# A recurrent layer with a mixture of experts: final loads in the last expert step with rings of eight, and W2 in eight indirect loads a step

## The edit

The indirect loads of W2 are cut in two: eight of 128 x 4096 elements a step, each issued when its own eighth of the weights has been used, instead of four of 128 x 8192; the weights lie in DRAM accordingly. W_out is requested after 8 of the 32 groups of the last step's first product, four tiles of x after 16, four tiles of s after 32, and four more tiles of x and s behind the last store of results. In the final stage x, s and the gathered rows have rings of eight buffers instead of four, and the first of the two scaled terms of the weighted sum moves from VectorE to ScalarE.

```diff
-    w2d = din("w2d", (NE * 4 * 128, 8192))
+    w2d = din("w2d", (NE * 8 * 128, 4096))
-    xe = [sb("xe%d" % i, (128, D), F32, H1 + 16384 + 4096 * i) for i in range(4)]
-    se = [sb("se%d" % i, (128, D), BF16, H1 + 32768 + 2048 * i) for i in range(4)]
+    xe = [sb("xe%d" % i, (128, D), F32, H1 + 16384 + 4096 * i) for i in range(NX)]
+    se = [sb("se%d" % i, (128, D), BF16, H1 + 49152 + 2048 * i) for i in range(NX)]
...
-    mt1 = sb("mt1", (128, D), F32, H2 + 16384)
+    yg1 = [sb("yg1%d" % i, (128, D), BF16, H2 + 2048 * i) for i in range(8)]
+    yg2 = [sb("yg2%d" % i, (128, D), BF16, H2 + 16384 + 2048 * i) for i in range(8)]
+    mt1 = [sb("mt1%d" % i, (128, D), F32, H2 + 32768 + 4096 * i) for i in range(2)]
...
# SyncE
+            def end_x(n):
+                e.dma_start(out=xe[n % NX], in_=x_own[n * 128:(n + 1) * 128, :]).then_inc(s_x[n % NX], 16)
+
+            def end_s(n):
+                e.dma_start(out=se[n % NX], in_=s_scr[n * 128:(n + 1) * 128, :]).then_inc(s_se[n % NX], 16)
+
+            e.wait_ge(p_w1, 32 * (NS - 1) + 16)
+            for n in range(4):
+                end_x(n)
+            e.wait_ge(s_sst, 16 * NT)
             e.wait_ge(p_w1, 32 * NS)
-            for tau in range(2):
-                e.dma_start(out=xe[tau], in_=x_own[tau * 128:(tau + 1) * 128, :]).then_inc(s_xe[tau], 16)
-                e.wait_ge(s_sst, 16 * NT)
-                e.dma_start(out=se[tau], in_=s_scr[tau * 128:(tau + 1) * 128, :]).then_inc(s_se[tau], 16)
+            for n in range(4):
+                end_s(n)
...
             e.dma_start(out=y_scr[(NS - 1) * 512:NS * 512, :].rearrange("(b p) d -> p b d", p=128),
                         in_=ytm).then_inc(s_yst, 16)
+            for n in range(4, NX):
+                end_x(n)
+                end_s(n)
             for tau in range(NT):
-                n = tau + 2
-                if n < NT:
-                    if n >= 4:
-                        e.wait_ge(v_o, n - 3)
-                    e.dma_start(out=xe[n % 4], in_=x_own[n * 128:(n + 1) * 128, :]).then_inc(s_xe[n % 4], 16)
-                    e.dma_start(out=se[n % 4], in_=s_scr[n * 128:(n + 1) * 128, :]).then_inc(s_se[n % 4], 16)
                 e.wait_ge(v_o, tau + 1)
                 e.dma_start(out=y_out[tau * 128:(tau + 1) * 128, :], in_=ob[tau % 2]
                             ).then_inc(s_out[tau % 2], 16)
+                if tau + NX < NT:
+                    end_x(tau + NX)
+                    end_s(tau + NX)
...
# GpSimd
-                for d in range(4):
-                    e.wait_ge(p_w2, 8 * i + 2 * d + 2)
-                    e.indirect_dma_start(w2h[:, 2 * d:2 * d + 2].rearrange("p a k f -> p (a k f)"), None, w2d,
+                for d in range(8):
+                    e.wait_ge(p_w2, 8 * i + d + 1)
+                    e.indirect_dma_start(w2h[:, d].rearrange("p k f -> p (k f)"), None, w2d,
                                          bass.IndirectOffsetOnAxis(ap=widx[:, i, d:d + 1], axis=0),
-                                         bounds_check=last_w, oob_is_err=False).then_inc(s_w2n[d], 16)
-            e.wait_ge(p_w1, 32 * NS)
+                                         bounds_check=last_w, oob_is_err=False).then_inc(s_w2[d], 16)
+            e.wait_ge(p_w1, 32 * (NS - 1) + 8)
             e.dma_start(out=wout_t, in_=w_outd).then_inc(s_wout, 16)
+            e.wait_ge(s_sst, 16 * NT)
             e.dma_start(out=boutb, in_=b_out_d).then_inc(s_bout, 16)
...
             for tau in range(NT):
-                if tau >= 4:
-                    e.wait_ge(v_moe, tau - 3)
-                e.indirect_dma_start(yg1[tau % 4], None, y_scr,
+                if tau >= 8:
+                    e.wait_ge(a_m1, tau - 7)
+                e.indirect_dma_start(yg1[tau % 8], None, y_scr,
...
# TensorE
-                    if i == 0:
-                        e.wait_ge(s_w2[d], 16)
-                    elif d % 2 == 0:
-                        e.wait_ge(s_w2n[d // 2], 16 * i)
+                    e.wait_ge(s_w2[d], 16 * (i + 1))
...
# ScalarE
+            def first_share(tau):
+                e.wait_ge(s_g[tau % 8], 32 * (tau // 8 + 1))
+                if tau >= 2:
+                    e.wait_ge(v_moe, tau - 1)
+                e.activation(mt1[tau % 2], yg1[tau % 8], AF.Copy, scale=rw1[:, tau:tau + 1]).then_inc(a_m1, 1)
+
+            first_share(0)
+            first_share(1)
             for tau in range(NT + 1):
                 if tau < NT:
...
                     e.activation(moeT[tau % 2], bank_bf(6 + tau % 2), AF.Copy).then_inc(a_mt, 1)
+                if tau + 2 < NT:
+                    first_share(tau + 2)
...
# VectorE
             def combine(tau):
-                b = tau % 4
-                e.wait_ge(s_g1[b], 16 * (tau // 4 + 1))
-                if tau > 0:
-                    e.wait_ge(v_moe, tau)
-                e.tensor_scalar(mt1, yg1[b], rw1[:, tau:tau + 1], None, ALU.mult).then_inc(v_mt1, 1)
-                e.wait_ge(s_g2[b], 16 * (tau // 4 + 1))
+                e.wait_ge(a_m1, tau + 1)
                 if tau >= 2:
                     e.wait_ge(p_mt, tau - 1)
-                e.wait_ge(v_mt1, tau + 1)
-                e.scalar_tensor_tensor(moe[tau % 2], yg2[b], rw2[:, tau:tau + 1], mt1,
+                e.scalar_tensor_tensor(moe[tau % 2], yg2[tau % 8], rw2[:, tau:tau + 1], mt1[tau % 2],
                                        ALU.mult, ALU.add).then_inc(v_moe, 1)
```

More of the change, by code:

```diff
@@ L43 @@
                ("negdup", 1), ("rev8", NE), ("iota8", NE), ("bgate", NE), ("pcol", 1),
-               ("pcol1", 1), ("tau2", 2 * NT), ("iota15", NS), ("pc128", 4), ("tri8", NE * NE),
+               ("pcol1", 1), ("tau2", 2 * NT), ("iota15", NS), ("pc128", 8), ("tri8", NE * NE),
                ("b2pm", NE * 8), ("b1pm", NE * 32)):
@@ L193, in build_nc @@
     total = rtab("total", (128, 1))
+    hii = rtab("hii", (128, 2, NT), I32)
     exi, sel_r, sel_s, nfull, chg, wrow, wrow1 = [rtab(n, (128, NS)) for n in (
@@ L206, in build_nc @@
     steps = rres("steps", (128, NS), I32)
-    widx = rres("widx", (128, NS, 4), I32)
+    widx = rres("widx", (128, NS, 8), I32)
     widx1 = rres("widx1", (128, NS, 2), I32)
     tok = rres("tok", (128, NB), I32)
-    hii = rres("hii", (128, 2, NT), I32)
     rw1, rw2 = rres("rw1", (128, NT)), rres("rw2", (128, NT))
@@ L224, in build_nc @@
     wout_t = sb("wout_t", (128, 8, D), BF16, H1)
-    xe = [sb("xe%d" % i, (128, D), F32, H1 + 16384 + 4096 * i) for i in range(4)]
-    se = [sb("se%d" % i, (128, D), BF16, H1 + 32768 + 2048 * i) for i in range(4)]
[L227 to L231, removed]
-    mt1 = sb("mt1", (128, D), F32, H2 + 16384)
-    moe = [sb("moe%d" % i, (128, D), BF16, H2 + 20480 + 2048 * i) for i in range(2)]
-    moeT = [sb("moeT%d" % i, (128, D), BF16, H2 + 24576 + 2048 * i) for i in range(2)]
+    xe = [sb("xe%d" % i, (128, D), F32, H1 + 16384 + 4096 * i) for i in range(NX)]
+    se = [sb("se%d" % i, (128, D), BF16, H1 + 49152 + 2048 * i) for i in range(NX)]
+    boutb = sb("boutb", (1, D), BF16, LOW + 16384)
+    yg1 = [sb("yg1%d" % i, (128, D), BF16, H2 + 2048 * i) for i in range(8)]
+    yg2 = [sb("yg2%d" % i, (128, D), BF16, H2 + 16384 + 2048 * i) for i in range(8)]
+    mt1 = [sb("mt1%d" % i, (128, D), F32, H2 + 32768 + 4096 * i) for i in range(2)]
+    moe = [sb("moe%d" % i, (128, D), BF16, H2 + 40960 + 2048 * i) for i in range(2)]
+    moeT = [sb("moeT%d" % i, (128, D), BF16, H2 + 45056 + 2048 * i) for i in range(2)]
+    ob = [sb("ob%d" % i, (128, D), F32, H2 + 49152 + 4096 * i) for i in range(2)]
+    gsl = [sb("gsl%d" % i, (128, D), BF16, H2 + 57344 + 2048 * i) for i in range(2)]
     off = [LOW + 44224]
@@ L306, in build_nc @@
         s_w1n = [sem("s_w1n%d" % i) for i in range(2)]
-        s_w2n = [sem("s_w2n%d" % i) for i in range(4)]
         s_sst = sem("s_sst")
@@ L310, in build_nc @@
         s_wout, s_bout = sem("s_wout"), sem("s_bout")
[L311 to L314, removed]
+        s_se = [sem("s_se%d" % i) for i in range(NX)]
+        s_g = [sem("s_g%d" % i) for i in range(8)]
         s_out = [sem("s_out%d" % i) for i in range(2)]
@@ L327, in build_nc @@
             "a_af", "a_c0h", "a_ch", "a_yt", "a_s", "a_edl")]
-        a_w1, a_w2, a_tr, a_mt, a_sg = [sem(n) for n in ("a_w1", "a_w2", "a_tr", "a_mt", "a_sg")]
+        a_w1, a_w2, a_tr, a_mt, a_sg, a_m1 = [sem(n) for n in (
+            "a_w1", "a_w2", "a_tr", "a_mt", "a_sg", "a_m1")]
         v_dec, v_zero, v_zarg, v_lt, v_plo, v_pz, v_em, v_elo = [sem(n) for n in (
@@ L336, in build_nc @@
         v_y, v_ybs, v_yag, v_t1, v_t2, v_y2 = [sem(n) for n in ("v_y", "v_ybs", "v_yag", "v_t1", "v_t2", "v_y2")]
-        v_w1, v_w2, v_tr, v_mt1, v_moe, v_gs, v_o = [sem(n) for n in (
-            "v_w1", "v_w2", "v_tr", "v_mt1", "v_moe", "v_gs", "v_o")]
+        v_w1, v_w2, v_tr, v_moe, v_gs, v_o = [sem(n) for n in (
+            "v_w1", "v_w2", "v_tr", "v_moe", "v_gs", "v_o")]
         q_eps, q_rs, q_mu, q_nm = [sem(n) for n in ("q_eps", "q_rs", "q_mu", "q_nm")]
```

(44 more changed lines are left out.)

## What the kernel has to compute

```python
xn = _layernorm(x)                                     # x: 2 x 8192 x 1024
s = recurrent(xn)      # q, v, gate projections, decayed prefix sum, norm, Wo
t = xn @ W_in + b_in
probs = softmax(t @ W_gate + b_gate)                   # 8 experts
route = top-2 of probs, normalised
mid = relu(einsum('nd,edh->neh', t, W1) + b1)          # 1024 -> 4096
eout = einsum('neh,ehd->ned', mid, W2) + b2            # 4096 -> 1024
moe_out = einsum('ne,ned->nd', route, eout)
out = x + s * silu(moe_out @ W_out + b_out)
```

## Baseline

| what | us |
|---|---|
| median of 3 runs | 1663.55 (1657.47 to 1723.62) |
| the profiled execution, its own time | 1663.65 |
| span of its slowest core (core 1) | 1661.8 |
| spans of the 8 cores | 1627.4 to 1661.8 |
| TensorE busy | 1502.0 (90% of the span) |
| VectorE busy | 590.9 |
| ScalarE busy | 494.3 |
| GpSimd busy | 285.3 |
| indirect and other GpSimd loads | 163.65 MB |
| chain of waits, PE share | 79% |
| chain of waits, DMA share | 8% |

### Profiler output for the unedited kernel

One profiled execution on the slowest core, in us unless ns is written; L12 is line 12 of the kernel. 1 busy time (PEld: TensorE's weight loads), 2 busy tenths in 40 slices (PEclk: granted clock), 3 DMA queues, 4 the chain that ended last, 5 costly groups with the idle time before them and its releaser, 6 DMA issues.

```text
span 1661.8 us, 26270 instructions; the slowest of 8 cores (1627.4 to 1661.8 us)
## 1 busy us (share of the span) xinstructions
PE 1502.0 (90%) x11663; PEld 797.9 (48%) x11678; DVE 590.9 (36%) x901; ACT 494.3 (30%) x603; POOL 285.3 (17%) x390
## 2 busy tenths in 40 slices
PE   3998999997899999699999699989999989987487
PEld 1554445543644545544445454464444464447233
DVE  3866578553420211421121321142011142125367
ACT  4876633333420111421110321142111042125233
POOL 2433211222200100300100210030010030011440
PEclk9999999999699999699999689979999969985699
DMA  9999903573469889748979819946988960003797
GB/s 236 278 270 283 209 21 71 98 144 77 102 127 163 167 152 166 153 115 153 166 148 165 178 41 157 179 133 126 158 173 140 168 150 26 1 26 78 192 314 229
DMA packets 55600, 246.42 MB, mean 148 GB/s; under 512 B 13502, under 2 KB 13758, under 8 KB 47552
## 3 DMA queue, kind: packets, MB, share of 16 engines
q0 software_dynamic: 25968, 163.65, 54.9%
q1 hardware_dynamic: 26928, 76.16, 13.5%
q10 hardware_dynamic: 2592, 4.94, 0.8%
HBM read 601.22 MB, written 32.51 MB: 381 GB/s over the span
## 4 chain that ended last, share of the span: by engine, by line
PE 79%; DMA 8%; DVE 4%; issue 3%; ACT 2%; POOL 2%; another core or an unknown queue 1%; SPq 0%; DVEq 0%; ACTq 0%; POOLq 0%
PE ps_all L832 29%; PE ps_all L809 27%; PE ps_all L561 16%; PE ps_all L554 4%; DMA hg<-h_scr,tok 3%; DVE mid L1332 2%; DMA xst<-x_pre 2%; PE ps_all L777 1%; DMA xst<-x_own 1%; DMA w1h<-w1d 1%; ACT xnp L885 1%; DVE ob L1371 1%; DVE moe L1362 1%; POOL hg L483 1%
## 5 line engine op out<-in xcount | busy, mean ns | idle before, releaser
L809 PE MATMUL ps_all<-hgT,w1h 128*128 128x0 bf16 x3840 | 515.3, 283 | 23.8 <-issue 10.2
L832 PE MATMUL ps_all<-mid,w2h 128*128 128x0 bf16 x3840 | 495.0, 280 | 17.5 <-issue 13.7
L809 PEld LDWEIGHTS ps_all<-hgT,w1h 128*128 128x128 bf16 x3840 | 260.4, 101 | 264.6 <-issue 23.5
L832 PEld LDWEIGHTS ps_all<-mid,w2h 128*128 128x128 bf16 x3840 | 253.1, 101 | 243.3 <-issue 17.6
L1332 DVE TENSOR_SCALAR mid<-ps_all,b1s 128x512 bf16<-128x512 f32 x240 | 173.6, 748 | 397.3 <-PE ps_all L809 345.6
L998 ACT ACTIVATE mid<-ps_all,b1s 128x512 bf16<-128x512 f32 x240 | 159.3, 687 | 426.7 <-PE ps_all L809 402.9
L1340 DVE TENSOR_SCALAR yT<-ps_all,b2s 128x512 bf16<-128x512 f32 x60 | 45.1, 751 | 467.1 <-PE ps_all L832 467.1
L1006 ACT ACTIVATE yT<-ps_all,b2s 128x512 bf16<-128x512 f32 x60 | 41.2, 687 | 421.2 <-PE ps_all L832 421.2
L528 POOL DMA_INDIRECT w2h<-w2d,widx x56 | 55.3, 988 | 476.0 <-PE ps_all L832 476.0
L523 POOL DMA_INDIRECT w1h<-w1d,widx x28 | 27.8, 993 | 468.5 <-PE ps_all L809 468.5
L1039 DVE BATCH_NORM_STATS2 bst<-xst 128x6 f32<-128x512 f32 x128 | 81.0, 675 | 36.9 <-DMA xst<-x_pre 19.9
(11 more groups left out here) (188 smaller groups left out, 1090.0 us busy)
## 6 DMA issues: line engine op xcount, KB each, us to landing
xst<-x_pre SPq DMA_DIRECT2D x48, 512.0 KB, 11.4
y_scr<-ytm SPq DMA_DIRECT2D x15, 1024.0 KB
xst<-x_own SPq DMA_DIRECT2D x16, 512.0 KB, 9.2
w1h<-w1d POOLq DMA_DIRECT2D x8, 1024.0 KB, 15.3
w2h<-w2d POOLq DMA_DIRECT2D x8, 1024.0 KB, 11.4
xe<-x_own SPq DMA_DIRECT2D x16, 512.0 KB
y_out<-ob SPq DMA_DIRECT2D x16, 512.0 KB
h_scr<-hb ACTq DMA_DIRECT2D x16, 256.0 KB, 8.4
```

Of the source, the lines that this page charges most:

```text
L809: ins = e.matmul(bank(4 + f % 4).shape_from_register(sr), w1h[:, f // 4, kc, (f % 4) * 128:(f % 4 + 1) * 128], hgT[:, kc, :].shape_from_re ...
L832: ins = e.matmul(bank(d % 2).shape_from_register(sr), w2h[:, d, fc, :], mid[:, fc, :].shape_from_register(sr), start=(fc == 0), stop=(fc = ...
```

## On the chip

Slower: a run takes 1.4% more time than it did.

The changed kernel takes 1682.13 us (median of 5) against 1660.27 us: 1.0139 times the kernel before, 95% interval 1.0119 to 1.016, about 22 us slower. The profiled execution took 1678.52 us.

What follows compares the result with a forecast made beforehand. It took DMA to set the pace at expert changes, and TensorE to become the last stage's limit, with DMA limiting the gain. 1663.5 - 14 (last stage) - 2 (split) = 1647 us, range 1630 to 1664.

Steps and rivals of the forecast that it cites:

- 14 us gained in the final stage: Last stage, 16 tiles: TensorE becomes the limit, so 14 of its 16 us of waiting go.
- 2 us at the expert changes: End of an expert's last step: splitting the W2 loads gains 2 us, although earlier requests join a DMA backlog.
- the additional GpSimd issues: Expert changes: extra GpSimd issues count against the split's 2 us gain; no size given.
- idle time of VectorE's doing: Last stage: of TensorE's 16 us waiting, 11.9 us is for the combined tile, a wait that comes from VectorE.
- 0.75 us a tile: Last stage: VectorE loses its 0.75 us product to ScalarE and waits less ahead of L1371, where 25.3 us went.
- 86 us of transfers: Last stage: 26.3 MB remaining at 305 GB/s take 86 us, which still fits, with no room to spare.
- the DMA engines set the pace there: Expert changes: DMA engines, not request order, limit the stretch requesting W2 pairs, busy 1.00 at 161 GB/s.
- The way in which it could end slower: Early loads delay the last step, sixteen gathers and eight loads the first tile: about 20 us against 8 gained, 1675 us.

Runs made afterwards that it cites:

- the new end: Changed kernel with W2 in four loads as before: early loads of W_out, x and s, rings of eight, first scaled term on ScalarE; 1675.31 us, 1.0071 times before.
- the first trace: Original profiled execution of the kernel before, without edit; slowest core 1, 1661.8 us; that kernel's median 1660.27 us.
- the second: Second trace of the kernel before, run again with no edit; 1663.75 us, 0.9991 times before.

## Looking back

### Why the prediction was wrong

The forecast was 14 us gained in the final stage and 2 us at the expert changes, 1647 us. Measured were 22 us lost: 1682.13 us, 1.0139 times before (1.0119 to 1.016). Two of its steps failed: it put no price on the additional requests, which cost some 14 us, and it counted the new end as 14 us gained, which lost 12. Each is shown by a run of its own, with its ratio to the kernel before on the same chip.

- **Main cause, first half: twice as many indirect loads lengthen the short steps.** With only the split of W2 the kernel took 1676.07 us, 1.0087 times before (1.0056 to 1.0117), some 14 us. The forecast had set "the additional GpSimd issues" against a gain of 2 us, without a price. On the die with the long empty steps the half of a short step in which the requests are issued takes 12.8 us instead of 11.4, also where the expert does not change and nothing is moved; over six short steps these halves took 82.8 us instead of 73.2 on one and the same chip (means of four cores), and on the other die 95.4 and 95.1. The eight full steps did not change (886.7 us and 886.5, means of the eight cores). Between the requests TensorE has gaps that no other engine accounts for. Whether the eight GpSimd requests make them, or TensorE's eight waits instead of four, was not separated.
- **Main cause, second half: too much requested at once at the start of the final stage.** With only the new end the kernel took 1675.31 us, 1.0071 times before (1.0043 to 1.0099); with the same buffers, the same early loads and the same work on ScalarE, but the tiles of x and s and the gathers requested four ahead instead of eight (called paced below), it took 1667.23 us, 0.9998 times before (0.9967 to 1.003). The first scaled term came 8.1 to 11.0 us after the first gather's request in the changed kernel, behind x and s for tiles that were not needed yet, and 4.9 to 6.6 us in the paced one (before, where it waits for one gather only, 3.3 to 3.7). On the die with the long empty steps ScalarE's first silu came 2.5 to 17 us after its product was ready, in the paced kernel at most 1.5 us. What ScalarE waits for there is not shown in the records. Whether x and s or the gathers ahead did the harm was not separated either.
- **The gain in the final stage was mis-sized.** The forecast took 90 us of stage less 74 us of TensorE's work, 16 us, for idle time of VectorE's doing and expected 14 of it back. Its 90 us, from 1572 to 1662, leave out the first tile's product and reach past the last one. From the first to the last product of that trace, and from there to the end (length, busy us of TensorE, then of its weight loads and the other engines, clock, DMA share, GB/s):

```profile
1564.68:1655.12 90.44, 78.57 (x399) 33.56 (x398) 62.93 (x57) 29.18 (x30) 29.96 (x25) 0.93 0.86 270
1655.12:1661.80 6.68, 0.00 (x0) 0.00 (x0) 2.45 (x2) 1.02 (x1) 0.00 (x0) 0.80 0.38 157
```

  So TensorE was idle for 11.9 us between its products, and the last 6.7 us, in which the last tile is finished, are 6.7 us in the changed kernel too: 14 us were not there to be had. The products of core 5 took 89.9 us against 92.3, 2.4 us less. In the paced kernel they took 85.6 against 88.3 (means of cores 0 to 3, with these the cores of the long empty steps in both traces), and the last step 36.4 against 33.4. VectorE did lose its 0.75 us a tile, but its waiting did not end: in the paced kernel it waits 15.1 us for output stores, which have two buffers, and 12.1 us for something the profile does not name. The forecast had also computed 86 us of transfers for the stage, which "still fits, with no room to spare"; 90 us less 14 are 76, and it did not say where the other 10 us of transfers would run. The DMA engines are still busy 0.97 of the time at 317 GB/s in the middle of the paced kernel's stage.
- **Right in mechanism: the split brings nothing at the expert changes.** The forecast said that the DMA engines set the pace there and not the order of the requests, and still counted 2 us. The DMA engines were busy 0.99 of the time at 161 GB/s where the pieces are requested, as before (1.00, 161). With the split alone TensorE's waits for the gather behind the pieces are 135.6 us, summed over the eight cores; in three traces with four loads they are 110.6, 122.6 and 127.2. The 2 us were not there.
- **The way in which it could end slower was named, and underrated.** It said that the early loads would delay the last step and the crowd of requests the first tile, some 20 us against a gain of 8, 1675 us. That lies outside the range that it then gave, 1630 to 1664. On core 5 the last step went from 32.9 to 37.1 us and the way to the first product from 17.4 to 21.9. It was right in kind. That the new end alone cost the same 12 us is luck: on the four cores with the long empty steps the last step and the way took 7.8 us more (means), not 20, and the products 2.5 us more, where it had counted 8 gained. And it lacked the other half, the price of the split.

The Trainium skill, page "DMA: Bandwidth & Descriptors", section "Issuing engines are not separate DMA queues", says that transfers started by different engines end on the same 16 DMA engines and interleave. The runs fit this: the loads of x and s came from SyncE, the gathers from GpSimd, and the first scaled term came 8.1 to 11.0 us after its gather's request with both eight tiles ahead and 4.9 to 6.6 us with both four ahead.

### What to carry to other kernels

Where a stage's transfers already keep the DMA engines busy (here 0.94 of the time at 305 GB/s), deeper rings may only bring forward transfers that nothing waits for yet: eight tiles ahead cost 0.71%, four ahead nothing. To request first what starts the chain of work is what this suggests; no run tried it by itself. Price a split of loads by all the steps in which it is issued, also those in which it moves nothing, and look at the shortest steps first. Count the idle time that a change can win back between the first and the last instruction of the work that limits the stage, not over a window around it. Before a few microseconds are explained from two traces, take a second trace of the unchanged kernel, on the same chip.

### What the runs showed of the hardware that was not expected

- The same program has its nearly empty steps long on one die in one execution and on the other in another: step 13 took 33.7 us on core 1 and 26.9 us on core 5 in the first trace, and 26.7 and 34.6 us in the second. Within the runs on one chip the side did not change, whichever of the kernels ran: in all 48 executions on two chips whose cores all had a granted clock above 0.9, cores 4 to 7 have the longer mean span, in all 22 on a third chip cores 0 to 3. So it goes with the chip, or with the occasion on which it was used, and not with the program. Full steps take the same time on both dies (887.1 and 886.5 us a core for eight of them in the first trace, means over four cores). On cores 1 and 5 most of the difference is in the first half of the step (16 us or 22 to 24), and in some traces it has stretches of up to 2.5 us in which TensorE, ScalarE and VectorE all stand still and no releaser on the core is found. The cause was not looked for further.
- An indirect load whose indices are all out of bounds still costs: GpSimd is busy 0.99 us with it. Of the 56 additional loads a core, 28 belong to its seven expert changes and 28 are skipped; packets under 512 B rose from 13,502 to 17,981. This would fit 16 for each of the 56 and 128 for each of the 28 skipped ones (4,480), but for one; no run counts the packets of one load by itself.
